# More row buffers, turned slots kept in SBUF, and weights asked for earlier in a macaron block on eight cores

## What was changed

The buffers for normalised rows become four in each of three places (`ys`, `yb`, `y1`). The turned slots 3 to 15 stay in SBUF, in the halves of the `inn` tiles that are still empty, and are neither stored nor loaded again. The 11 results that go through DRAM are every third or fourth slot instead of the last 11. In the values ScalarE turns and normalises one block further ahead. A head's weights are asked for when the projections of the head before the last one end, the output weights ahead of the last copies, and four of the 28 copies are issued during the values. All seven row buffers are filled at the start, the small constants go through other queues, and the first expert weights wait for the shared expert's first matmuls.

```diff
-A2_ORDER = [36, 37, 38] + list(range(36))
-SPILLS = [[s for s in range(NS) if s >= NRES], [s for s in A2_ORDER if s >= NRES]]
+
+KEPT = list(range(3, 16))
+A2_ORDER = [36, 37, 38] + KEPT + [0, 1, 2] + list(range(16, 36))
+NK = 3 + len(KEPT)
+
+SPILLED = [s for s in range(NS) if s % 7 in (3, 6)]
+SPILLS = [SPILLED, [s for s in A2_ORDER if s in SPILLED]]
+RANK = {s: r for r, s in enumerate(s for s in range(NS) if s not in SPILLED)}
 NSP = NS - NRES
+assert len(SPILLED) == NSP
 COLLECT = [(0, 6), (6, 5), (11, 5)]
 
 
 def a_order(h):
     return A2_ORDER if h else list(range(NS))
+
+
+def row_buf(j):
+
+    return j if j in (2, 3) else j % 2
+
+
+def before(s):
+
+    return s - 3 if s > 18 else s % 3
...
     ys = [at(f"ys{i}", [128, D], BF16, IN + 20 * KB + 2 * KB * i) for i in range(2)]
+    ys += [at(f"ys{i}", [128, D], BF16, IN + 56 * KB + 2 * KB * i) for i in (2, 3)]
...
+    half = at("half", [128, NRES, 2, 512], BF16, IN)
...
-    yb = [at(f"yb{i}", [128, D], BF16, IN + 28 * KB + 2 * KB * i) for i in range(2)]
+    yb = [at(f"yb{i}", [128, D], BF16, (IN + 28 * KB if i < 2 else ST) + 2 * KB * i)
+          for i in range(4)]
...
-    y1 = [at(f"y1_{i}", [128, D], BF16, IN + 48 * KB + 2 * KB * i) for i in range(2)]
+    y1 = [at(f"y1_{i}", [128, D], BF16, (IN + 48 * KB if i < 2 else ST + 4 * KB) + 2 * KB * i)
+          for i in range(4)]
...
+    def kept(s):
+
+        i = 2 * (s - KEPT[0])
+        return half[:, i:i + 2, 1, :]
+
+    def kept_block(s, k):
+        return half[:, 2 * (s - KEPT[0]) + k // 4, 1, til(k % 4)]
...
-                        if p > 2:
+                        if p >= NK:
                             w.wait_ge(S[f"al{p % 8}"], f, p)
                         src = xA[p % 8]
                     x = expert(s)
                     ps = take(w, ("a", f, h, s))
                     for k in range(8):
-                        i = e.matmul(ps[:], src[:, k, :], we[h][:, x, k, :],
+                        i = e.matmul(ps[:], kept_block(s, k) if s in KEPT else src[:, k, :],
+                                     we[h][:, x, k, :],
...
-                turn_tile(("t", "b", j), yb[j % 2])
-
-            turn(0)
-            turn(1)
+                turn_tile(("t", "b", j), yb[j % 4])
+
+            for j in range(3):
+                turn(j)
...
-                if j + 2 < NT:
-                    turn(j + 2)
+                if j + 3 < NT:
+                    turn(j + 3)
...
-            if s < NRES:
+            if s in RANK:
                 if h == 0 and s == 0:
                     for q in range(7):
                         w.wait_ge(S[f"xs{q}"], f, 14 + q if q < 2 else 7 + q)
-                dst = inn[s][:, 4 * h:4 * h + 4, :]
+                if h:
+                    w.wait_ge(mm, "a", f, 1, s)
+                    if RANK[s] < 2 * len(KEPT):
+                        w.wait_ge(mm, "a", f, 1, KEPT[RANK[s] // 2])
+                dst = inn[RANK[s]][:, 4 * h:4 * h + 4, :]
...
-            if j > 1:
-                w.wait_ge(mm, "t", n, j - 2)
-                w.wait_ge(S[f"ys{j % 2}"], f, j - 2)
-            norm(n, j, ys[j % 2][:], xr[j % 7][:]).then_inc(*act.up("y", n, j))
+            if j > 3:
+                old = j - 2 if j > 5 else j - 4
+                w.wait_ge(mm, "t", n, old)
+                w.wait_ge(S[f"ys{j % 2}"], f, old)
+            elif f and j > 1:
+                w.wait_ge(mm, "m2", 15)
+            norm(n, j, ys[row_buf(j)][:], xr[j % 7][:]).then_inc(*act.up("y", n, j))
...
+                if s in KEPT:
+                    if s == KEPT[0]:
+                        for q in range(7):
+                            w.wait_ge(S[f"xs{q}"], f, 14 + q if q < 2 else 7 + q)
+                        w.wait_ge(mm, "ix", f)
+                        w.wait_ge(mm, "s2", f, 15, 1)
+                    e.copy(kept(s), bank16(key).rearrange("p (a m) -> p a m", m=512)).then_inc(
+                        *read_up(act, key))
+                    return
                 if s > 2:
-                    w.wait_ge(S[f"xTs{s % 3}"], f, s - 3)
-                    w.wait_ge(mm, "a", f, 0, s - 3)
+                    w.wait_ge(S[f"xTs{s % 3}"], f, before(s))
+                    w.wait_ge(mm, "a", f, 0, before(s))
...
-                if j > 1:
-                    w.wait_ge(mm, "t", "b", j - 2)
-                    w.wait_ge(S[f"yb{j % 2}"], j - 2)
-                norm("b", j, yb[j % 2][:], X[j][:]).then_inc(*act.up("y", "b", j))
-
-            row_b(0)
-            for j in range(NT):
-                if j + 1 < NT:
-                    row_b(j + 1)
+                if j > 3:
+                    w.wait_ge(mm, "t", "b", j - 4)
+                    w.wait_ge(S[f"yb{j % 4}"], j - 4)
+                norm("b", j, yb[j % 4][:], X[j][:]).then_inc(*act.up("y", "b", j))
+
+            def turned_b(j):
                 key = ("t", "b", j)
                 w.wait_ge(mm, *key)
                 e.copy(yT[:, :, til(j)],
                        bank16(key).rearrange("p (k m) -> p k m", m=128)).then_inc(
                     *read_up(act, key))
+
+            row_b(0)
+            row_b(1)
+            turned_b(0)
+            row_b(2)
+            turned_b(1)
+            for j in range(NT):
+                if j + 3 < NT:
+                    row_b(j + 3)
+                if j + 2 < NT:
+                    turned_b(j + 2)
...
                     in_=d_wr.partition_broadcast(128)).then_inc(*S["wrb0"].up(0, by=16))
         shared_in(0, 1, (2, 3))
         shared_in(0, 2)
+        w.wait_ge(mm, "s1", 0, 0, 11)
         tables_in(0)
         for x in range(4):
             expert_in(0, 0, 0, x)
         experts(0)
+        for i in range(4):
+            w.wait_ge(mm, "v", 3 * i + 3, 1)
+            narrow(i)
         for n in range(8):
-            if n:
-                w.wait_ge(mm, "pj", n, 7)
-                if n + 1 < 8:
-                    head_in(n + 1)
+            w.wait_ge(mm, "pj", n, 7)
+            if n < 6:
+                head_in(n + 2)
+            if n == 7:
+                e.dma_start(out=wo[:].rearrange("p a b -> p (a b)"), in_=d_wo).then_inc(
+                    *S["wo"].up("wo", by=16))
             w.wait_ge(mm, "F", n, 0)
-            for i in range(7 * n // 2, 7 * (n + 1) // 2):
+            for i in range(4 + 3 * n, 7 + 3 * n):
                 narrow(i)
-        w.wait_ge(mm, "pj", 7, 7)
-        e.dma_start(out=wo[:].rearrange("p a b -> p (a b)"), in_=d_wo).then_inc(
-            *S["wo"].up("wo", by=16))
...
-            for s in range(36):
-                w.wait_ge(act, "read", "xt", f, s)
-                e.dma_start(out=d_xt[f][s],
-                            in_=xT[s % 3][:].rearrange("p a b -> p (a b)")).then_inc(
-                    *S[f"xTs{s % 3}"].up(f, s, by=16))
-                if s - 2 >= NRES:
+            for s in range(NS):
+                if s < 36 and s not in KEPT:
+                    w.wait_ge(act, "read", "xt", f, s)
+                    e.dma_start(out=d_xt[f][s],
+                                in_=xT[s % 3][:].rearrange("p a b -> p (a b)")).then_inc(
...
-        for j in range(4):
+        for j in range(7):
...
-            w.wait_ge(mm, *(("o", j - 2) if j > 1 else ("pj", 7, 7)))
-            e.dma_start(out=y1[j % 2][:], in_=rows(d_y[1], j)).then_inc(
-                *S[f"y1l{j % 2}"].up(j, by=16))
+            if j > 3:
+                w.wait_ge(mm, "o", j - 4)
+            elif j > 1:
+                w.wait_ge(dve, "read", "F", 7, 15)
+            else:
+                w.wait_ge(mm, "pj", 7, 7)
+            e.dma_start(out=y1[j % 4][:], in_=rows(d_y[1], j)).then_inc(
+                *S[f"y1l{j % 4}"].up(j, by=16))
```

More of the change, by code:

```diff
@@ L119, in build_pass @@
     d_xt = [scratch(f"xt{f}", [NS, 128, D], BF16) for f in range(2)]
-    d_in = [scratch(f"in{f}", [NS - NRES, 128, D], BF16) for f in range(2)]
+    d_in = [scratch(f"in{f}", [NSP, 128, D], BF16) for f in range(2)]
     d_o = [[scratch(f"eo{f}{h}", [NS * 128, 512], BF16) for h in range(2)] for f in range(2)]
@@ L247, in build_pass @@
     c_s = scf[:, 121:160]
-    names = (["mm", "act", "dve", "pool", "const", "sc", "wrb0", "wrb1", "we00", "we01", "we10", "we11",
+    names = (["mm", "act", "dve", "pool", "const", "ngm", "cst", "sc", "wrb0", "wrb1", "we00", "we01", "we10", "we11",
               "wv", "wqk0", "wqk1", "prj", "wo", "gb", "x1s", "x1l", "x2s", "cp0", "cp1", "cp2",
               "cp3", "ost"]
-             + [f"{n}{i}" for n, k in (("xl", 7), ("xs", 7), ("ys", 2), ("yb", 2), ("xg", 5),
+             + [f"{n}{i}" for n, k in (("xl", 7), ("xs", 7), ("ys", 4), ("yb", 4), ("xg", 5),
                                        ("xTs", 3), ("al", 8), ("xS", 4), ("sp", 2), ("ob", 8),
                                        ("gt", 4), ("ga", 16),
-                                       ("xr", 16), ("y1l", 2), ("ws1_", 4), ("ws2_", 4),
+                                       ("xr", 16), ("y1l", 4), ("ws1_", 4), ("ws2_", 4),
```

(116 more changed lines are left out.)

10 lines of the change are left out of this document (5 added, 5 removed).

## The program it belongs to

```python
x = x + 0.5 * ffn(layernorm(x))      # f = 0
x = x + attn(layernorm(x))
x = x + 0.5 * ffn(layernorm(x))      # f = 1

# ffn: 8 experts, top 2 of a softmax router, and a shared expert (2048 wide)
inter = square(relu(binned @ w1_stack[e].T)); outb = inter @ w2_stack[e].T
out = square(relu(x @ ws1.T)) @ ws2.T + moe_out

# attn: linear attention, 16 heads of 64, 256 features
q_f, k_f = elu(q @ proj) + 1, elu(k @ proj) + 1
attn = q_f @ (k_f.T @ v) / (q_f @ sum(k_f))
x = layernorm(residual + attn @ w_out.T + b_out)
x = layernorm(x + gelu(x @ w1.T + b1) @ w2.T + b2)
```

## The kernel as it stood

| what | value |
|---|---|
| time, median of 3 | 2574.1 us (2550.57 to 2814.55) |
| profiled execution | 2558.24 us |
| its span, slowest core | 2556.1 us |
| PE busy | 2022.8 us (79%) |
| DVE busy | 1033.6 us (40%) |
| ACT busy | 915.4 us (36%) |
| HBM, read and written | 372.29 MB and 128.97 MB |
| chain that ended last | PE 57%, DMA 24%, DVE 8%, ACT 5% |

### Its profile

The page is one execution under the profiler, slowest core; times in us unless marked ns, Lnnn a source line. Parts: engine busy times, 40 slices in busy tenths (PEclk is TensorE's granted clock), DMA queues, the critical chain, the costliest instruction groups (busy, mean ns, idle before and its releaser), DMA issues.

```text
span 2556.1 us, 31094 instructions; the slowest of 8 cores (2506.7 to 2556.1 us)
## 1 busy us (share of the span) xinstructions
PE 2022.8 (79%) x11234; PEld 948.2 (37%) x11234; DVE 1033.6 (40%) x1901; ACT 915.4 (36%) x1417; POOL 351.4 (14%) x421
## 2 busy tenths in 40 slices
PE   2798977597952677667578999999929999879991
PEld 1343444243421222333333444444414444545440
DVE  2699622130126006677724030212254994223034
ACT  2344344121312435455435323223224552532330
POOL 1000143000225000000113000000000003510045
PEclk9899999898976889898689999999969999999996
DMA  9821599949793218878893310102672217984697
GB/s 211 187 100 57 136 217 209 172 135 184 227 230 108 98 62 107 107 101 131 111 185 84 66 66 1 66 17 91 165 192 82 84 58 202 267 283 132 234 294 232
DMA packets 123500, 363.66 MB, mean 142 GB/s; under 512 B 16396, under 2 KB 42300, under 8 KB 111712
## 3 DMA queue, kind: packets, MB, share of 16 engines
q0 software_dynamic: 35088, 181.29, 38.0%
q1 hardware_dynamic: 88128, 176.20, 20.2%
q10 hardware_dynamic: 144, 4.19, 0.5%
HBM read 372.29 MB, written 128.97 MB: 196 GB/s over the span
## 4 chain that ended last, share of the span: by engine, by line
PE 57%; DMA 24%; DVE 8%; ACT 5%; issue 2%; POOL 2%; another core or an unknown queue 1%; SPq 0%; POOLq 0%; ACTq 0%; DVEq 0%
PE PB L424 9%; PE PB L555 9%; PE PB L567 9%; PE PB L324 7%; PE PB L337 6%; PE PB L404 6%; DMA xg<-y_a,idx 3%; DMA xt<-xT 3%; PE PB L441 3%; PE PB L451 3%; DMA in<-sp 2%; DMA wqk<-wqk 2%; DMA wo_s<-wout 2%; DMA eo<-ob 2%; PE PB L536 2%
## 5 line engine op out<-in xcount | busy, mean ns | idle before, releaser
L614 DVE SCALAR_TENSOR_TENSOR junk<-xr,wrb 128x1024 f32<-128x1024 f32 x256 | 296.4, 1219 | 23.4 <-DMA wrb<-wr 15.4
L404 PE MATMUL PB<-we,xT 128*128 x864 | 224.2, 407 | 43.2 <-DMA xT<-xt 16.0
L337 PE MATMUL PB<-ws,hS 128*128 128x512 bf16 x1024 | 229.7, 382 | 1.7 <-ACT hS L945 1.5
L324 PE MATMUL PB<-yTs,ws 128*128 128x512 bf16 x1024 | 226.0, 382 | 2.4 <-ACT yTs L921 2.4
L555 PE MATMUL PB<-y3T,wm 128*128 128x512 bf16 x1024 | 224.7, 382 | 3.6 <-ACT xh L908 3.6
L567 PE MATMUL PB<-wm,hM 128*128 128x512 bf16 x1024 | 226.5, 379 | 0.0
L424 PE MATMUL PB<-we,inn 128*128 x896 | 202.4, 388 | 15.6 <-ACT ob L992 14.4
L901 ACT ACTIVATE rs<-mv,ngm 128x1 f32<-128x1 f32 x80 | 23.6, 295 | 460.8 <-DVE nm L604 330.1
L764 DVE TENSOR_TENSOR rl<-rl 128x512 bf16<-128x512 bf16 x156 | 66.0, 424 | 289.3 <-ACT rl L981 283.8
L601 DVE BATCH_NORM_STATS2 bst<-PB 128x6 f32<-128x512 f32 x32 | 22.4, 699 | 388.4 <-PE PB L574 341.9
L992 ACT CAST ob<-PB 128x512 bf16<-128x512 f32 x156 | 90.6, 588 | 247.5 <-PE PB L424 159.9
(11 more groups left out here) (167 smaller groups left out, 2620.4 us busy)
## 6 DMA issues: line engine op xcount, KB each, us to landing
eo<-ob SPq DMA_DIRECT2D x156, 128.0 KB
xt<-xT SPq DMA_DIRECT2D x72, 256.0 KB
xr<-x SPq DMA_DIRECT2D x32, 512.0 KB, 4.7
we<-w1h POOLq DMA_DIRECT2D x16, 1024.0 KB, 26.1
xs<-xr SPq DMA_DIRECT2D x32, 512.0 KB, 2.9
we<-w2h POOLq DMA_DIRECT2D x16, 1024.0 KB, 31.7
X<-xs SPq DMA_DIRECT2D x32, 512.0 KB
c_w<-w2h POOLq DMA_DIRECT2D x16, 1024.0 KB, 25.5
```

Of the source, the lines that this page charges most:

```text
L324: i = e.matmul(ps[:], ws1[fc // 4][:, k, til(fc % 4)], yTs[g % 2][:, k, :], start=(k == 0), stop=(k == 7))
L337: i = e.matmul(ps[:], hS[:, fc, til(t)], ws2[fc // 4][:, fc % 4, tok(half)], start=(fc == 0), stop=(fc == 15))
L404: i = e.matmul(ps[:], src[:, k, :], we[h][:, x, k, :], start=(k == 0), stop=(k == 7))
L614: e.scalar_tensor_tensor(junk[x % 2][:], xr[j % 7][:], 1.0, wrb[:, x, :], ALU.mult, ALU.mult, accum_out=r_L[:, j, x:x + 1]).then_inc(*dve. ...
```

## On the chip

New time over old: 0.9275, so faster.

The changed kernel takes 2377.99 us (median of 10 runs, from 2368.29) against 2565.81 us before (median of 10, from 2550.57): a ratio of 0.9275, 95% interval 0.9238 to 0.9312. That is 186 us less (0.0725 of 2566) on the same arithmetic. In some executions the cores of one die or of both ran at a lower granted clock and took longer; the ratios and their intervals go by the others. The slowest core of the profiled execution spans 2373.6 us, its TensorE clock was granted at 0.929 (0.910 before).

What follows compares the result with a forecast made beforehand. PE, busy 79% of the span, was taken to stand waiting for rows and head weights. Terms 50 + 27 + 18 + 24 + 14 + 25 = 158 us, less about a quarter, left 120 from about 2560: 2440 us, range 2390 to 2495.

Steps and rivals of the forecast that it cites:

- the output projection: Output projection: of PE's 20.4 us of waits for reloaded rows `y`, 18 us should go.
- A quarter comes back as waits for DMA and VectorE.: Whole kernel: about a quarter of the 158 us sum returns as longer waits for DMA and VectorE, leaving 120.
- Shorter waits are worth their length.: PE's waits: removed waits gain about their length, as 27 of 28.7 us for `wqk` and 18 of 20.4 for `y`.
- Values, 50 us.: Values: with a block of work ahead, the period falls from about 8.5 us towards 4 to 5, 50 us over 16 blocks.
- The four copies meet idle DMA there: Values: the four copies issued there find idle DMA, whose share read 0.26 from 800 to 900 us.
- Head weights, 27 us.: Heads: the 28.7 us wait for `wqk` should go, each weight being asked for a whole step earlier; 27 us taken.
- Second shared expert, 24 us.: Second shared expert: the 33.64 us store the third row waits for leaves the chain; 24 us gained.
- VectorE's logits: Second shared expert: once the store leaves the chain, VectorE's logits hold the stage, so the gain is put at 24 us.
- First start, 14 us.: First shared expert's start: the 34.36 us load moves forward but competes with the weights, so 14 us.
- Experts, 25 us.: Experts: thirteen 0.25 MB slots spared a store and load per feed-forward, plus spread spills, give 25 us for both.

## Afterwards

### Why the prediction was wrong

The forecast was 2440 us with a range of 2390 to 2495; the kernel takes 2378. The direction and the places were right. Two steps failed. The parts were added up to 158 us, and then a quarter, 38 us, was taken off for waits that would come back elsewhere; and the experts were put at 25 us, where their stages gave 53.4. Some waits did come back through the DMA queues: the values gave 39.5 us of 50 and the first start (the first rows of the first shared expert) nothing of 14, some 25 us together. But the experts gave 28 us more than their term and the output projection 8, so that the stages of the median core (the median of the eight cores in each stage) give 170 us, its span 171, and the time of the slowest core 186. Without the discount the forecast would have been 2402 us, still 24 us above the measured time.

The main cause of the measured outcome: TensorE stood waiting for other engines, for row buffers, for head weights and for slots that went through DRAM, in stages that follow one another, and most of what was taken away there reached the end. The largest part is in the values, where a block of work is normalised, turned and projected for each of the 16 row tiles. With only the order of ScalarE and TensorE there put back, the kernel took 2447.84 us, some 67 of the 186 us, and the stage itself 50 us more; a block takes 3.90 us with work ahead and 8 to 9 without.

Step by step:

- **A quarter comes back as waits for DMA and VectorE.** This step failed as a discount on the whole sum. With one part undone at a time the kernel lost 67 us (the order in the values), 38 (no kept slots), 36 (the last eleven results through DRAM), 20 (GpSimd's queue around the heads), 29 (two row buffers in the shared experts) and 24 (two in the output projection), 214 in all and more than the 186 that all parts bring together. The two parts in the experts need each other, and their 74 us against 53.4 gained make up most of the excess. The dense layers and the last sums keep their lengths to within about 1.5 us in every kernel, whenever they start. But in other places waits are taken back: with two row buffers in the shared experts again, these two stages lost 40.6 us and the span of the median core 25.9, as the experts and the values behind them ran shorter. So the discount had something real behind it, in stages that are held by DMA, and not everywhere.
- **Shorter waits are worth their length.** In two stages they were worth more, which the sum had no term for. Idle TensorE ran the matmuls that followed at a lower granted clock: with the old order in the values, the 16 matmuls of a block took 5.31 us under a clock of 0.68 after waits of 2.7 us, and 3.62 us under 1.00 without the waits. In the output projection a mean matmul took 418 ns with 23.6 us of waits for rows, 383 ns with 6.5, so the projection gave 26.1 us and not 18. The mean clock of the profiled core rose from 0.910 to 0.929.
- **Values, 50 us.** The mechanism was right. The working behind the size was not: a period that falls from 8.5 us to between 4 and 5 gives 56 to 72 us over 16 blocks, and not 50. The order alone gave 50.0 us with the copies beside it, and about 57 without them (155.7 us before, 99.1 with the new order and no copies in this stage). The stage as a whole gained 39.5, because the four copies cost it 17 us. "The four copies meet idle DMA there" was wrong: the DMA share had been 0.26 only while the values were slow. At the new pace their own traffic takes 47% of the engines' time, and the copies took another 47%; one row's store then took 25.45 us, and ScalarE waited for its buffer.
- **Head weights, 27 us.** Right: 25.3 us, and with the weights asked for late again the wait of 30.5 us and 29.8 us of stage came back.
- **Second shared expert, 24 us.** The size was right (26.5 us), the reasons in part. The store did not leave the chain. It takes 35.57 us and is now mostly hidden behind the matmuls of the first group of rows; ScalarE still waits 8.56 us for it and TensorE then 5.7 us, since the new buffer shares its place with the results that ScalarE writes there. Before, the store of 33.64 us was the one that the fourth row waited for; the third row's ended 5.6 us sooner. Nor did VectorE's logits hold the stage: from 1850 to 1975 us TensorE is busy for 122.0 of 125 us and VectorE for 112.1.
- **First start, 14 us.** Wrong: minus 0.9. The first matmul on the shared expert's weights came 20 us sooner (31.9 us against 52.2), but the first group's last result of the first layer left PSUM 2 us later (86.5 us against 84.6, medians of the cores). The DMA engines are full from the start (share 0.88, 1.00 and 1.01 in the first three stretches of 25 us before, 0.84, 0.99 and 1.03 now). Two things arrive late through them. One is the last of the weights of the shared expert's second layer. Landing times of the eight weight loads of the shared expert, kernel before, where the last is issued at 9.9 us:

```profile
DMA to landing us min/median/max: 13.8/48.9/74.5
```

The same in the changed kernel, where the last is issued at 7.9 us:

```profile
DMA to landing us min/median/max: 15.4/55.4/79.2
```

The last load lands at 9.9 + 74.5 = 84.4 and at 7.9 + 79.2 = 87.1 us. The other is new with the change: the stores of the third and the fourth row, for which ScalarE waits before it writes results in their place:

```profile
78.37 0.60 ACT L988 ACTIVATE hS<-PB 128x512 bf16<-128x512 f32 x1 [9.28 <-DMA y_a<-ys]
...
85.60 0.60 ACT L988 ACTIVATE hS<-PB 128x512 bf16<-128x512 f32 x1 [2.18 <-DMA y_a<-ys]
```

TensorE goes on at 87.27 us, when both are through. Which of the two holds the stage was not tested. Nothing is won back behind this point: the three later groups of four rows take 183.3 us before and 183.6 in the changed kernel, and VectorE, which computes the router's logits, is busy for 49.7 of the 50 us from 200 to 250 us in both. The granted clock fell as well: from 50 to 100 us it is 0.80 in the changed kernel and was 1.00 before. What was tested: with two row buffers but seven rows loaded at once the stage ended 13 us later, so in the first start the extra buffers only pay for the early loads.
- **Experts, 25 us.** Mis-sized, and the other step that failed: 53.4 us. The prediction gave one size for the kept slots and the spread spills together, without a working, beside a DMA share of 1.02. Without the kept slots the kernel lost 38 us, with the spills bunched at the end 36; each part alone leaves the other's limit standing, late reloads in the one case and VectorE waiting for a spill buffer in the other. The DMA share stayed full, 1.05 in the stretch where it was 1.02.

What stays open is the rest of some 11 us between the median core and the slowest: the slowest core was 25.8 us above the median before and 14.6 in the changed kernel, but 12 to 33 us in the six other runs, so it is chance as much as the change.

### What to carry to other kernels

Where the same few instructions of two engines wait for each other in turn and both are under half busy, count the period of one block against the busier engine's own time; working one block further ahead gave most of the difference here, and four buffers with the old order did not. Take no general discount off a sum of waits in stages that follow one another. Look stage by stage for the next limit: full DMA engines at the first start, a copy beside the values, a second limit behind the first in the experts. Two parts that lift two limits of one stage are to be sized together. An idle DMA share belongs to the pace at which it was read: before moving copies into such a stage, scale its own traffic to the new pace. And where a new buffer shares its place with another tile, the wait for its store moves to the writer of that tile.

### What was not expected of the hardware

Short waits of TensorE in every block cost more than their length: with waits of 2.7 us the granted clock over the next 16 matmuls was 0.68, and they took 5.31 us instead of 3.62. One long wait did not do this to the whole: in the kernel with two row buffers in the shared experts TensorE waited 52.12 us at a stretch, and the mean clock of its profiled core was 0.934, against 0.929 in the changed kernel.

A copy from DRAM to DRAM on GpSimd's queue slowed another engine's stores, and even their issue: SyncE needed 8.71 us to issue one store that takes 0.43 us without the copies.
